# A four-stage graph network on one core: search and first rows spread over engines, other router and expert shares, ScalarE weighting two chunks of a quad

### What is the reference?

```python
x = x + gnn0(layernorm(x), src, dst)      # two SAGE layers on rows weighted by a softmax
x = x + ffn0(layernorm(x))                # slice attention
x = x + gnn1(layernorm(x), src, dst)      # two GAT layers: 4 heads (layer one), then 1 head
x = x + ffn1(layernorm(x), src, dst)      # 4 experts, top 2 by a GAT router

# gnn0
w = softmax(raw_weights)
wx = x * w
out1 = relu(sage_mean(wx, W_self1, W_neigh1, b1)) + wx
out2 = relu(sage_mean(out1, W_self2, W_neigh2, b2)) + out1
# sage_mean(h): h @ W_self.T + (segment_sum(h[src], dst) / max(deg, 1)) @ W_neigh.T + b

# gat_conv, per head: softmax over the edges of a node of leaky_relu(es[src] + ed[dst]) weighs h[src]
out = segment_sum(h[src] * alpha[:, :, None], dst)

# experts
for ei in range(4):
    out = out + g[ei][..., None] * (gelu(x @ W1[ei] + b1[ei]) @ W2[ei] + b2[ei])
```

### Which lines change?

1. Search: the 25 buckets are counted one by one (a one-hot of 400 columns and a scan of 400 each) in place of one comparison and one scan over 10000; the router's are counted and shared five buckets per turn inside the turns of SAGE 1 in place of between them.
2. First rows: ScalarE sums and squares the rows (52 activations with an accumulated output) while VectorE searches, then writes normalized rows, unweighted, to the table, which is stored inside the search's block. The softmax weight is folded into the SAGE 1 weights (four ScalarE activations), and each table row tile is multiplied by it during SAGE 1, one operation a turn on VectorE. The blocks `layer_stats` and `weighted_rows` ahead of SAGE 1 are gone, as are the statistics operations inside the placing and the weight load ahead of each SAGE layer.
3. GAT layer one: ScalarE weights two chunks of each quad, VectorE two.
4. Router: 280 chunks (70 quads) with 45 expert units beside them, 7 after. VectorE takes the sums of the quad before later in its turn. After the sum, ScalarE and GpSimd combine 4 pairs, VectorE the other 9, of which 5 have their last expert unmade at that time.

```diff
-    need = -(-edges[0] * edges[1] // P) + BUCKETS
-    return -(-need // RING) * RING
+    need = (edges[0] * edges[1] + BUCKETS * (P - 1)) // P
+    return -(-need // group) * group
+GRAPH_CHUNKS = chunks_of(GRAPH_EDGES, RING)
+ROUTER_CHUNKS = chunks_of(ROUTER_EDGES, QUAD)
...
+    def count(self, v, b):
+        nv, c, E, J = self.nc.vector, self.c, self.placing.E, self.placing.J
+        at = bass.ds(b * J, J)
+        v.do(nv.tensor_scalar(self.oh[:, at], self.hi[:, :], c.iota[0:E, bass.ds(b, 1)], None, ALU.is_equal))
+        v.did(nv.tensor_tensor_scan(self.pre[:, at], self.oh[:, at], c.zero[0:E, 0:1].broadcast_to([E, J]), 0.0, ALU.add, ALU.add))
+    def share(self, v, b):
+        J = self.placing.J
+        at = bass.ds(b * J, J)
+        v.did(self.nc.vector.scalar_tensor_tensor(self.pre[:, at], self.pre[:, at], self.tot[0:self.placing.E, 6, bass.ds(b, 1)],
+                                                  self.oh[:, at], ALU.add, ALU.mult))
...
+        # find_slots: vector
+                if piece == 1:
+                    for b in range(BUCKETS):
+                        finding.count(v, b)
+                        if b == BUCKETS // 2:
+                            dve.wait_ge(c.opened, 16 * n)
+                            v.do(nv.tensor_reduce(m[:, 0:1], row(c.rows, "raw"), AX.X, ALU.max))
+                            v.did(nv.tensor_scalar(m[:, 1:2], m[:, 0:1], -1.0, None, ALU.mult))
+                if piece == 3:
+                    for b in range(BUCKETS):
+                        finding.share(v, b)
+                    dve.wait_ge(c.act_step.sem, c.rooted)
+                    v.did(nv.reciprocal(m[:, 3:4], m[:, 2:3]))
+                    v.do(nv.reciprocal(rstd, square))
+                    v.did(nv.tensor_tensor(shift, away, rstd, ALU.mult))
+        # find_slots: scalar
+            act.wait_ge(c.opened, 16 * n)
+            for t in range(T):
+                ins = nc.scalar.activation(rows(t), c.x[:, t, :], ACT.Identity, accum_out=total[:, t:t + 1])
+            a.did(ins)
+            act.wait_ge(c.pool_step.sem, c.centred)
+            for t in range(T):
+                ins = nc.scalar.activation(rows(t), c.x[:, t, :], ACT.Square, bias=away[:, t:t + 1], accum_out=square[:, t:t + 1])
+            a.do(ins)
+            act.wait_ge(c.dve_step.sem, c.negated)
+            a.did(nc.scalar.activation(c.w_soft[:, :], row(c.rows, "raw"), ACT.Exp, bias=m[:, 1:2], accum_out=m[:, 2:3]))
+            a.did(nc.scalar.activation(wf[:, :], c.feat[:, 6:8], ACT.Exp, bias=m[:, 1:2]))
+            a.did(nc.scalar.activation(square, square, ACT.Sqrt, bias=c.eps[:, 0:1], scale=1.0 / D))
+            act.wait_ge(c.dve_step.sem, c.normal)
+            for t in range(T):
+                nc.scalar.activation(rows(t), c.x[:, t, :], ACT.Identity, scale=rstd[:, t:t + 1], bias=shift[:, t:t + 1]).then_inc(c.scaled.sem, 1)
+            act.wait_ge(c.dve_step.sem, c.softened)
+            for h in range(4):
+                a.did(nc.scalar.activation(c.sw[0][:, h, :], c.sw[0][:, h, :], ACT.Identity, scale=wf[:, h % 2:h % 2 + 1]))
+        # find_slots: sync
+            for i in range(T // 2):
+                sp.wait_ge(c.scaled.sem, scaled_at + 2 * i + 2)
+                sp.dma_start(c.dram.rearrange("(t p) f -> p t f", p=P)[:, 2 * i:2 * i + 2, :],
+                             c.table[:, 2 * i:2 * i + 2, 0:SUM_ROW]).then_inc(c.stored.sem, 16)
+            sp.wait_ge(c.stored.sem, c.stored.base)
...
-            dve.wait_ge(c.opened, 16 * 6)
-            with dve.Fori(0, T) as i:
-                ...
-                v.did(tile_stats(nc, c, i))
-            with dve.Fori(T, groups) as i:
+            with dve.Fori(0, groups) as i:
...
-            cuts = [0] + ([2 + 3 * piece for piece in range(Finding.PIECES)] if finding else []) + [turns]
+            cuts = [0, 1, 6, 8, 13, 13, 16, turns] if finding else [0, turns]
...
+                            if u % 3 == 1 and u // 3 < each:
+                                if piece == 1:
+                                    finding.count(v, (i - lo) * each + u // 3)
+                                else:
+                                    finding.share(v, (i - lo) * each + u // 3)
...
-    share = QUAD - 1 if spread_out else QUAD
+    share = QUAD - 2 if spread_out else QUAD
...
-                    k = QUAD * q + QUAD - 1
-                    for h in range(heads):
-                        ins = nc.scalar.activation(g[:, k % RING, h * C:(h + 1) * C], ...)
-                    ins.then_inc(c.scaled.sem, 1)
+                    for k in range(QUAD * q + share, QUAD * q + QUAD):
+                        for h in range(heads):
+                            ins = nc.scalar.activation(g[:, k % RING, h * C:(h + 1) * C], ...)
+                        ins.then_inc(c.scaled.sem, 1)
...
         # narrow_sum: vector
-                if q:
-                    taken(before)
                 (the waits for the gathers and for the looked-up terms, the reduction to factor, the copy to e)
-                if q:
-                    add(before, 0, tiles[at])
                 v.wait()
                 nv.tensor_tensor(e[:, :, 0:K], g[:, ring, cols.e:cols.e + K], factor[:, :, :], ALU.mult).then_inc(c.expo.sem, 1)
                 if q:
-                    add(before, 1, tiles[at + 1])
+                    taken(before)
+                    add(before, 0, tiles[at])
...
+        if part == "vector" and u == 5 and not self.residual:
+            eng.wait_ge(c.rows_in.sem, self.rows_at + i + 1)
+            rows = flat(c.table[:, bass.ds(i, 1), 0:D])
+            nc.vector.tensor_tensor(rows, rows, c.w_soft[:, :], ALU.mult)
...
-        load(nc, c, [(flat(w[:, :, :]), ins[f"sage{k}"])])
+        w = c.sw[k - 1]
...
-RATE = (14, 3)
+RATE = (36, 7)
-SPILL, BACK = 4, 12
+SPILL, AHEAD, SHARED = 4, 4, 4
+BACK = 2 * SHARED + AHEAD
...
-            for pair in range(early, PAIRS):
+            for pair in pairs:
                 n = (E - 1) * PAIRS + pair
-                for u in range(tiles):
-                    experts.biased(dve, n, u, o[:, u, :])
-                ...
-                for s in range(1, E - 1):
+                if pair in late:
+                    for u in range(tiles):
+                        experts.biased(dve, n, u, o[:, u, :])
+                    ...
+                for s in range(1, E - 1 if pair in late else E):
...
-            for pair in range(early):
+            for pair in range(SHARED):
```

More of the change, by code:

```diff
@@ L422, in finding_tensors, with find_slots @@
     ):
-        yield di, si, hi, slot, ti, tj, oh, pre, tot, toti, begun
-def find_slots(nc, c, dst, src, placing, out, spots_dram, behind=()):
+        yield di, si, hi, slot, ti, tj, oh[:, :] if spare is None else spare, pre, tot, toti, begun
+def find_slots(nc, c, dst, src, placing, out, spots_dram, behind):
+    n = len(behind)
+    E, J = GRAPH_EDGES
+    spare = c.acc[0:E, :, :].rearrange("p t f -> p (t f)")[:, 0:BUCKETS * J // 2].bitcast(F16)
+    scaled_at, stored_at = c.scaled.base, c.stored.base
@@ L431, in find_slots, with _ @@
     ):
         finding = Finding(nc, c, placing, out, tensors, found[:, :, :])
-        stored_at = c.stored.base
+        total, away, square, shift, rstd = (c.bn[:, :, k] for k in range(5))
+        acted, pooled = c.act_step.base, c.pool_step.base
+        c.summed_rows, c.squared, c.rooted, c.centred = acted + 1, acted + 2, acted + 5, pooled + 1
+        @block.vector
+        def _(dve):
+            v = Steps(dve, c.dve_step)
+            nv = nc.vector
+            for piece in range(Finding.PIECES):
+                if piece == 1:
[5 more added lines that the diff above has]
+                            v.did(nv.tensor_scalar(m[:, 1:2], m[:, 0:1], -1.0, None, ALU.mult))
+                            c.negated = v.at + v.n
+                    v.wait()
+                if piece == 3:
+                    finding.shares_at = v.at + v.n
+                    for b in range(BUCKETS):
[4 more added lines that the diff above has]
+                    v.did(nv.tensor_tensor(shift, away, rstd, ALU.mult))
+                    c.normal = v.at + v.n
+                    v.did(nv.tensor_scalar(wf[:, :], wf[:, :], m[:, 3:4], None, ALU.mult))
+                    v.did(nv.tensor_scalar(c.w_soft[:, :], c.w_soft[:, :], m[:, 3:4], None, ALU.mult))
+                    c.softened = v.at + v.n
+                finding.vector(dve, v, piece)
+            v.end()
@@ new lines, in _ @@
+        @block.scalar
+        def _(act):
+            a = Steps(act, c.act_step)
+            rows = lambda t: c.table[:, t, 0:D]
+            act.wait_ge(c.opened, 16 * n)
[16 more added lines that the diff above has]
+                a.did(nc.scalar.activation(c.sw[0][:, h, :], c.sw[0][:, h, :], ACT.Identity, scale=wf[:, h % 2:h % 2 + 1]))
+            a.end()
@@ L435, in _ @@
+        @block.gpsimd
+        def _(pool):
+            p = Steps(pool, c.pool_step)
+            pool.wait_ge(c.act_step.sem, c.summed_rows)
```

(104 more changed lines are left out.)

75 lines of the change are left out of this document (27 added, 48 removed).

### What did one profiled run look like?

The page is one execution under the profiler, slowest core; times in us unless marked ns, Lnnn a source line. Parts: engine busy times, 40 slices in busy tenths (PEclk is TensorE's granted clock), DMA queues, the critical chain, the costliest instruction groups (busy, mean ns, idle before and its releaser), DMA issues. The chain is left out here.

```text
span 3460.3 us, 54804 instructions
## 1 busy us (share of the span) xinstructions
PE 2578.0 (75%) x11383; PEld 1791.6 (52%) x11384; DVE 2433.6 (70%) x8545; ACT 887.9 (26%) x2541; POOL 2085.0 (60%) x2135
## 2 busy tenths in 40 slices
PE   3954675777677777787877778867878784588888
PEld 1212343445433443533756666655666663577777
DVE  7966656555777777687677777766666666577777
ACT  1961000001333333221223333332111112222224
POOL 1765777774677777100057777755777773277773
PEclk9986777877899999898878888877888886599999
DMA  2004334434333334200034444433433433111133
GB/s 76 1 6 119 91 107 113 133 107 91 105 107 107 106 106 106 38 0 0 14 101 111 110 110 109 110 57 95 107 107 107 108 107 56 35 43 34 26 13 79
DMA packets 125358, 273.48 MB, mean 79 GB/s; under 512 B 41530, under 2 KB 67700, under 8 KB 124660
## 3 DMA queue, kind: packets, MB, share of 16 engines
q0 software_dynamic: 92608, 229.36, 27.3%
q1 hardware_dynamic: 32564, 41.96, 3.6%
HBM read 249.40 MB, written 21.66 MB: 78 GB/s over the span
## 5 line engine op out<-in xcount | busy, mean ns | idle before, releaser
L771 POOL DMA_INDIRECT g<-table_dram,graph_src x832 | 812.0, 976 | 336.0 <-PE sum L852 165.4
L852 PE MATMUL sum<-g,oh 128*128 128x257 f32 x1664 | 651.9, 488 | 361.5 <-DMA g<-table_dram,graph_src 141.7
L1242 PE MATMUL sum<-g,oh 128*128 128x260 f32 (+1 forms) x1664 | 561.2, 496 | 223.0 <-DVE oh L1169 112.2
L852 PEld LDWEIGHTS sum<-g,oh 128*128 128x128 f32 x1664 | 305.4, 223 | 649.3 <-issue 326.4
L790 DVE TENSOR_TENSOR acc<-acc,sum 128x257 f32 x832 | 352.2, 423 | 361.2 <-PE sum L852 323.3
L1242 PEld LDWEIGHTS sum<-g,oh 128*128 128x128 f32 x1664 | 392.3, 247 | 341.3 <-DVE oh L1169 137.0
L1118 POOL DMA_INDIRECT g<-heads_dram,graph_src x416 | 406.2, 976 | 131.3 <-issue 91.7
L1118 POOL DMA_INDIRECT g<-head_dram,graph_src x416 | 403.5, 970 | 131.2 <-issue 96.3
L1137 DVE TENSOR_TENSOR acc<-acc,sum 128x260 f32 (+1 forms) x832 | 352.5, 424 | 31.2 <-PE sum L1242 9.0
L1285 POOL DMA_INDIRECT g<-router_dram,router_src x288 | 272.4, 946 | 99.7 <-issue 79.4
L883 POOL MEMSET weights<- 128x1664 f32 (+2 forms) x3 | 3.2, 1063 | 478.9 <-ACTq L878 452.6
(11 more groups left out here) (415 smaller groups left out, 4128.2 us busy)
## 6 DMA issues: line engine op xcount, KB each, us to landing
g<-table_dram,graph_src POOLq DMA_INDIRECT x832, 2.8
table_dram<-table SPq DMA_DIRECT2D x26, 260.0 KB, 2.4
x<-in_x SPq DMA_DIRECT2D x2, 3328.0 KB, 13.3
g<-heads_dram,graph_src POOLq DMA_INDIRECT x416, 2.8
g<-head_dram,graph_src POOLq DMA_INDIRECT x416, 2.8
g<-router_dram,router_src POOLq DMA_INDIRECT x288, 2.3
w<-in_w SPq DMA_DIRECT2D x8, 512.0 KB
heads_dram<-table SPq DMA_DIRECT2D x13, 272.0 KB, 2.2
```

What stands on the lines that cost most here:

```text
L771: nc.gpsimd.indirect_dma_start(out=g[:, k % RING, :], out_offset=None, in_=c.dram, in_offset=bass.IndirectOffsetOnAxis(ap=slots.src[:, k:k ...
L852: nc.tensor.matmul(total[:, u % 4, 0:W], oh[:, u, :], g[:, u, 0:W], start=True, stop=True).then_inc(c.summed.sem, 1)
L1242: nc.tensor.matmul(total[:, u, 0:W], oh[:, k % RING, :], g[:, k % RING, 0:W], start=True, stop=True).then_inc(c.summed.sem, 1)
```

### How fast was the old version?

| stretch | what runs | PE | DVE | ACT | POOL | PE clock |
|---|---|---|---|---|---|---|
| 0 to 75 | search | 21.85 | 56.02 | 1.49 | 2.27 | 1.00 |
| 75 to 230 | placing | 142.29 | 150.23 | 152.54 | 120.83 | 0.98 |
| 230 to 295 | end of placing, norm, rows, start of SAGE 1 | 5.79 | 27.31 | 14.86 | 26.03 | 0.54 |
| 3050 to 3200 | router's sum and experts | 131.68 | 114.77 | 42.23 | 112.42 | 1.00 |
| 3370 to 3400 | after the sum: gates and experts | 27.88 | 19.21 | 9.73 | 0.50 | 1.00 |
| 3400 to 3461 | experts and gated sums | 53.53 | 51.65 | 31.73 | 33.15 | 0.97 |

### What did the forecast say?

Where the change acts, one serial chain or the gathers' pace was taken to set the time. Terms of -17, -4, -15, -8, -13 and -8 summed to -65 us, so 3392 us, range 3370 to 3425.

### What happened to the run time?

The kernel now needs 1.4% less time.

The changed kernel takes 3411.65 us (median, 3409.92 to 3416.62) against 3459.64 us for the kernel before on the same chip: a ratio of 0.9861, 95% interval 0.9848 to 0.9873, or 48 us less. The profiled execution has a span of 3414.8 us, 45.5 us under that of before.

What follows compares the result with a forecast made beforehand.

Steps and rivals of the forecast that it cites:

- last two terms: Router's 70 quads at 5.05 us, -13 us, and the stretch after the gates, -8 us.
- First rows, forecast -17 us: Ahead of SAGE 1: the serial 26 us goes, the placing starts about 9 us later, net -17 us.
- One price: First rows on ScalarE: a row tile's activation takes 0.42 us, with its accumulator read about 0.6 us.
- SAGE 1, forecast -15 us: SAGE 1's gathers: long search operations stall them; spread out they stall them less, -15 us.
- The ring of 16 chunks running full, the rival: SAGE 1, short instructions back to back: VectorE's pauses fill the ring; gathers 535 to 545 us, time 12 to 22 us longer.
- Weight load ahead of the second SAGE layer, forecast -4 us: Between SAGE 1 and SAGE 2: the weight load ahead of SAGE 2 goes, -4 us.
- GAT layer one, forecast -8 us: GAT layer one's gathers: relieving VectorE of one weighting a quad brings -8 us, of 12 us to SAGE 2's pace.
- The router's sum, forecast -13 us: Router: later sums remove most of TensorE's 44 us wait, paying for denser experts; 70 quads at 5.05 us, -13 us.
- The end, forecast -8 us: After the gates: three units fewer give 22 us on TensorE, but VectorE's gated sums bound it, -8 us.
- The strongest way to a slower time: GAT layer one: ScalarE's second chunk arrives late, 0.8 us a quad over 104 quads, +83 us; slower overall 0.03.
- its companion: Router: the wait stays while the experts make its quads 0.44 us longer, +30 us.

### Why was the prediction right in its range and wrong in its last two terms?

The kernel became 48 us faster (ratio 0.9861, 0.9848 to 0.9873), to 3411.65 us, where 3392 us was forecast with a range of 3370 to 3425 us. Of a forecast gain of 65 us, 17 us did not come. It stayed inside the range although its last two terms, -21 us together, brought nothing; that the term for the first SAGE layer was 5 us too small made up for a little of this by luck. Differences between runs are given by their ratios to the kernel before. The main cause is ahead of the second SAGE layer: the first rows, no longer made in a serial stretch, bring 16.4 us, the router's search, no longer run as long VectorE instructions beside the gathers, 19.9 us, and the early weight load 4.6 us. That is 40.9 of the 45.5 us between the two profiled spans. The first two were tested by runs of their own; the weight load is read from the two traces alone.

- **First rows, forecast -17 us: right.** The first gather moved from 281.6 to 265.2 us. The placing began 9.15 us later, with 9 us forecast. With the rows put back behind the placing the kernel took 3425.28 us, 13.5 us more by the ratios, and the first gather came 13.6 us later; the rest of the 16.4 us is taken to be the weight load ahead of the first SAGE layer, which this run left out too, less what the search by buckets costs (its placing ended 1.7 us later than in the kernel before). That was not tested. One price was off without effect: a row tile with its accumulator took 0.4 us, not 0.6 us, since ScalarE's accumulator read overlaps the next activation.
- **SAGE 1, forecast -15 us: right in cause, 5 us short.** In the kernel before, a GpSimd gather next to long VectorE work with two inputs in SBUF ended only after it: 13.47 us beside a scan of 13.49 us, 7.42 us beside a comparison of 6.82 us, 5.63 us beside the 25 shares, where 0.95 us is usual. Their excess, 23.7 us, is nearly all of the 24.3 us that this layer lost against the second SAGE layer. A reduction of 10.88 us with one input left the gathers beside it at 0.94 to 0.95 us, so length alone did not do it. With the same short instructions run back to back the kernel took 3418.81 us, 7.6 us more by the ratios, with 533.1 us of gathers instead of 523.7 us, 6.3 us of it in one gather beside the 25 shares. The ring of 16 chunks running full, the rival, cost 2.6 us there. No run put the long instructions back into the changed kernel. The Trainium skill, SBUF — State Buffer, section Who interferes with whom, has a VectorE instruction with two SBUF inputs contend with a GpSimd instruction that reads SBUF. By that rule, the trace agrees, as the gather's indices lie in SBUF. The same section of the Trainium skill infers that `tensor_tensor` leaves GpSimd's descriptor writing alone. That did not spare these gathers: a `tensor_tensor` comparison of 6.82 us held one for 7.42 us, and the measurement decides.
- **Weight load ahead of the second SAGE layer, forecast -4 us: right**: from the first layer's last gather to the second's first 47.3 us passed in place of 51.9 us, 4.6 us less.
- **GAT layer one, forecast -8 us: right in cause, too large.** Its gathers took 526.1 us, down 5.6 us, of the 12 us between it and the second SAGE layer's pace. With ScalarE weighting one chunk again they took 532.0 us and the kernel 3418.69 us, 4.5 us more by the ratios. The forecast had taken two thirds of those 12 us; not quite half came.
- **The router's sum, forecast -13 us: wrong; this is the step that failed.** It was said that taking the sums later would remove most of TensorE's wait for the rows, which would pay for the denser experts, at 5.05 us a quad. Quads took 5.3 us, and the gathers 370.8 us for 280 where 288 had taken 366.2 us. With the whole of the router and the final sums as before, the kernel took 3411.09 us, so this part of the change is worth nothing. The order is worth nothing: with it undone the kernel took 3412.81 us, a ratio of 0.9863 beside 0.9861, and TensorE waited 32 us for the rows in both. Nor is it mainly density: with 42 units beside the 70 quads the gathers took 365.4 us, about 3 us less, the end grew by 2.4 us, and the ratio was 0.9861 again. What kept the quad long was a place in VectorE's order that neither version moves. VectorE takes the expert products, for which it may stand 2 us and stood 36 us in all, ahead of the last four operations on the rows, and TensorE's next sum then waits up to 1.3 us for those. With the taking of the products put behind the rows, the kernel took 3391.77 us (ratio 0.9797, 0.9781 to 0.9813), 22 us less, and the router's gathers ran at 1.25 us each, 348.4 us for 280. The forecast had read the wait's size from the list of waits and taken its cause from the diff, without following VectorE's timeline back from the last operation before the wait.
- **The end, forecast -8 us: too large; 2 to 3 us came.** VectorE does bound it, as was said, but three units fewer on TensorE were bought with more on VectorE: 68 gated additions in place of 60, each up to 0.94 us instead of 0.47 us while GpSimd adds beside it. With GpSimd's additions cut to 8 of 256 columns, the other 248 left out, all were under 0.49 us, the end took 53.6 us in place of 66.1 us, and the kernel 3404.80 us, 10 us less. In the changed kernel TensorE now waits 11.3 us there for VectorE to take its products, against none before.

The strongest way to a slower time, ScalarE's second chunk late by 0.8 us a quad, did not happen; its companion, a router's quad longer by 0.44 us with its wait kept, did in half: much of the wait stayed and the quad grew by 0.21 us, but the quads were two fewer.

Not settled: the 2.1 us between layer one and the router's first gather. The stretch from layer two's last gather to the router's first lies between 103.9 and 107.2 us in all the kernels run, none of which touches it, so it is taken for chance.

### What carries over to other kernels?

Where GpSimd issues gathers that set the pace, look in its rows for gathers far longer than the median, and beside them for long VectorE work with two inputs in SBUF. Here, cutting that work into short instructions and spreading them over the gathers gave the time back; a long reduction with one input cost the gathers nothing and needs no cutting. Before a wait is credited to a reorder, follow the waited-for engine's timeline backwards from the operation that ended the wait; what stands there, here an instruction that itself waited for TensorE, is what must move. Work handed to GpSimd while VectorE adds beside it slowed VectorE here from 0.47 to 0.94 us an addition, so price it by rows in which both run. A wait that shrinks is not yet time gained: in the router TensorE's wait for the rows fell from 44 to 34 us beside denser experts, and the gathers took no less.

### What did the runs show that was not expected?

- One VectorE instruction with two SBUF inputs held a GpSimd gather until it was over, 13.47 us beside 13.49 us. 25 such instructions in a row without waits let two or three gathers pass and held the next for 7.22 us, while a scan with a one-input one-hot and a wait ahead of it cost a gather 0.38 us. A one-input reduction of 10.88 us cost nothing.
- The same hold is left in the changed kernel: in GAT layer two a product of 7.09 us with two inputs holds a gather for 7.54 us, in every kernel run, so up to an estimated 6.6 us (7.54 less the usual 0.95) may still be had there.
- VectorE's gated addition took 0.47 us alone and 0.94 us beside GpSimd's additions. GpSimd's took 0.90 us beside it and 0.73 us at the shortest; no run shows them alone.
- TensorE can pay for a wait a second time, in its clock. In the changed kernel's timeline 16 matmuls, 3.62 us elsewhere at a granted clock of 1.00, took 6.70 us behind a wait of 3.14 us for VectorE. The granted clock was 0.50, the lower of its two levels (1.2 GHz), from 3383 to 3387 us, and 0.66 on average between 3381 and 3391 us. After a wait of 1.36 us the same matmuls took 3.69 us, and after one of 6.79 us eight of them took 3.36 us where eight take 1.97 us elsewhere:

```profile
3383.14 6.70 PE L2257 MATMUL eprod<-w,hid 128*128 128x256 f32 x16 [3.14 <-DVE eo L2277]
...
3381.00:3391.00 10.00, 7.86 (x28) 6.59 (x29) 10.00 (x17) 3.29 (x9) 7.26 (x9) 0.66 0.28 93
```

(The second line is the window view: length, then busy us and instructions of TensorE, its weight loads, VectorE, ScalarE and GpSimd, the granted clock, the DMA share and GB/s.)
